# Mixture-of-experts rows: gathered once at the end, or added to their tokens tile by tile

**Trace summary.** The page is one execution under the profiler, slowest core; times in us unless marked ns, Lnnn a source line. Parts: engine busy times, 40 slices in busy tenths (PEclk is TensorE's granted clock), DMA queues, the critical chain, the costliest instruction groups (busy, mean ns, idle before and its releaser), DMA issues.

```text
span 2282.2 us, 31517 instructions
## 1 busy us (share of the span) xinstructions
PE 1917.5 (84%) x9728; PEld 822.9 (36%) x9729; DVE 1104.6 (48%) x1481; ACT 953.2 (42%) x1663; POOL 263.3 (12%) x215
## 2 busy tenths in 40 slices
PE   6799969999799675859999999999998449999980
PEld 2334423333244232323333333333332336666650
DVE  4662258775211415348777677677761301111115
ACT  3331237667311424324676577567676102112220
POOL 5042010000200203110000000000001230000005
PEclk9899979999899797968999999999999569999995
DMA  9011141001000003250000000000001710000003
GB/s 334 22 41 34 15 102 29 27 28 38 23 0 0 5 0 45 31 124 8 9 15 9 9 16 8 9 9 15 1 2 41 302 59 27 28 28 28 28 25 110
DMA packets 64104, 96.04 MB, mean 42 GB/s; under 512 B 11504, under 2 KB 56752, under 8 KB 62074
## 3 DMA queue, kind: packets, MB, share of 16 engines
q1 hardware_dynamic: 60922, 86.21, 13.1%
q0 software_dynamic: 3072, 8.39, 1.2%
HBM read 65.20 MB, written 28.97 MB: 41 GB/s over the span
## 4 chain that ended last, share of the span: by engine, by line
PE 56%; issue 7%; DVE 4%; ACT 2%; POOL 2%; DMA 1%; SPq 1%; DVEq 0%; ACTq 0%; POOLq 0%
PE ps L1159 10%; PE ps L1117 9%; PE ps L517 9%; PE ps L1807 8%; PE ps L1183 8%; PE ps L1822 5%; PE ps L1464 2%; DVE arena L1316 2%; PE ps L441 1%; PE ps L1218 1%; POOL arena L1921 1%; PE ps L1815 1%; DMA qparts<-arena 1%; ACT arena L1875 1%; PE ps L1801 1%
## 5 line engine op out<-in xcount | busy, mean ns | idle before, releaser
L1265 ACT ACTIVATE arena<-ps 128x512 f32<-128x512 f32 x1088 | 596.3, 598 | 281.1 <-PE ps L1183 280.7
L1316 DVE TENSOR_REDUCE arena<-ps 128x1 f32<-128x802 f32 (+1 forms) x512 | 498.0, 990 | 144.4 <-PE ps L1117 135.0
L517 PE MATMUL ps<-arena 128*128 (+1 forms) x832 | 383.2, 621 | 73.5 <-DVE arena L1605 23.2
L1117 PE MATMUL ps<-arena 97*128 97x401 bf16 (+2 forms) x1280 | 351.9, 358 | 47.4 <-DVE arena L1316 18.8
L1183 PE MATMUL ps<-arena 100*128 100x512 bf16 x1088 | 374.6, 386 | 5.4 <-issue 4.8
L1159 PE MATMUL ps<-arena 128*32 128x256 f32 x4352 | 348.9, 393 | 0.6 <-ACT arena L1265 0.3
L517 PEld LDWEIGHTS ps<-arena 128*128 128x128 f32 x832 | 164.1, 199 | 291.6 <-issue 291.6
L1807 PE MATMUL ps<-arena 128*128 x608 | 198.9, 470 | 29.2 <-ACT arena L1875 29.2
L1117 PEld LDWEIGHTS ps<-arena 97*128 97x128 bf16 x1280 | 96.1, 99 | 252.3 <-issue 123.5
L2002 DVE TENSOR_TENSOR arena<-ps,arena 128x352 f32<-128x352 f32 x76 | 40.0, 526 | 269.6 <-ACT arena L1882 197.5
L1313 DVE TENSOR_REDUCE arena<-ps 128x2 f32<-128x1024 f32 x128 | 154.5, 1221 | 27.7 <-PE ps L1117 27.2
(11 more groups left out here) (187 smaller groups left out, 1452.1 us busy)
## 6 DMA issues: line engine op xcount, KB each, us to landing
arena<-in_experts_w SPq DMA_DIRECT2D x8, 2176.0 KB, 17.6
arena<-qparts SPq DMA_DIRECT2D x192, 64.0 KB, 2.3
qparts<-arena SPq DMA_DIRECT2D x48, 128.0 KB, 2.0
rows_in<-arena SPq DMA_DIRECT2D x1, 5120.0 KB, 34.4
arena<-in_ctxT SPq DMA_DIRECT2D x3, 1664.0 KB, 8.7
kparts<-arena SPq DMA_DIRECT2D x24, 208.0 KB, 2.4
arena<-kparts SPq DMA_DIRECT2D x12, 416.0 KB, 14.6
arena<-rows_in SPq DMA_DIRECT2D x38, 128.0 KB, 2.1
```

Source lines behind the costliest of these rows:

```text
L517: ins = eng.matmul(out, w[:, k, m * P:(m + 1) * P], x[:, k, tok(c)], start=k == 0, stop=k == ktiles - 1)
L1117: ins = eng.matmul(slot_banks(s_static)[:, x, 0:n_keys], Qst[0:97, ring, heads[x], q * P:(q + 1) * P], Kst[0:97, at_head(ring * HG + heads ...
L1265: eng.activation(probs[:, keys_of(u, kt) % 2, h, :], ring_bank(r), ACT.Exp, bias=0.0).then_inc(ring_read.sem, 1)
L1316: eng.tensor_reduce(MX[:, par, heads[0] * QT + q, n % 2:n % 2 + 1], got, AX.XY, ALU.max).then_inc(slot_free.sem, 1)
```

**Starting point.**

| what | us |
|---|---|
| median of 3 executions | 2284.11 |
| span of the profiled execution | 2282.2 |
| busy: TensorE / VectorE / ScalarE / GpSimd | 1917.5 / 1104.6 / 953.2 / 263.3 |
| issue to landing of one store of 512 KB to `out`, median | 3.1 |
| issue to landing of one load of 128 KB from `rows_in`, median | 2.1 |
| clearing of `rows_in` (5120 KB), at the start of the kernel | 34.4 |
| VectorE's wait for the store of `mask_rows`, which SyncE issues after that clearing | 11.3, to 53.7 |
| first time-mix products of TensorE, 128 matmul records, without a break | 42.39 to 97.59 |

**Task.**

```python
logits = jnp.einsum('th,eh->te', xf, w_router)
probs = jax.nn.softmax(logits, axis=-1)
topw, topi = jax.lax.top_k(probs, 2)
topw = topw / jnp.sum(topw, axis=-1, keepdims=True)
...
gate = jax.nn.silu(jnp.einsum('th,eih->eti', xf, w_gate))
up = jnp.einsum('th,eih->eti', xf, w_up)
down = jnp.einsum('eti,ehi->eth', gate * up, w_down)
out = jnp.einsum('eth,te->th', down, combine)
...
x = _layernorm(x + out)
```

**Change tried.** Each row that is scattered gets four more words: the number of its token, the weight of the lesser expert, the difference of the two weights, and the number of its best expert. A new DRAM tensor `sums` begins as the token rows themselves. Per tile VectorE reads the words of the 128 rows and forms each row's weight, the copy out of PSUM multiplies by it, and GpSimd issues one indirect DMA that adds the 128 rows to their tokens in `sums`; each waits for the one before it. Padding rows go to 128 spare rows. At the end `sums` is loaded with four plain DMAs. The clearing of `rows_in` moves from the start of the kernel to the end of the first layer's feed-forward part, and `rows_out`, its clearing and the gathers are gone.

```diff
+ROW = D + 4
+ROW_ID, ROW_LESSER, ROW_GAP, ROW_BEST = range(D, ROW)
...
+        acc = place_of(NT, ROW)
+        acc_id = acc.bitcast(I32)
+        spare_row = f32(ffn_at, ROW)
...
-        back = f32(WA, 2, NT, D)
-        rows_in = nc.dram_tensor("rows_in", (TILES * P, D), F32, kind="Internal")
-        rows_out = nc.dram_tensor("rows_out", (TILES * P, D), F32, kind="Internal")
+        rows_id = rows.bitcast(U32)
+        rows_in = nc.dram_tensor("rows_in", (TILES * P, ROW), F32, kind="Internal")
+        sums = nc.dram_tensor("sums", (T + P, D), F32, kind="Internal")
...
-            eng.dma_start(rows_in.rearrange("(j p) d -> p j d", p=P),
-                          out_w[0][:, 0:1, :].broadcast_to([P, TILES, D])).then_inc(rows_cleared, 16)
-
-            spare = 2 * MIN_PAIRS + 4
-            eng.dma_start(rows_out.rearrange("(j p) d -> p j d", p=P)[:, spare:TILES, :],
-                          out_w[0][:, 0:1, :].broadcast_to([P, TILES - spare, D])).then_inc(rows_cleared, 16)
-            eng.wait_ge(rows_cleared, 32)
...
+            eng.wait_ge(spare_set, 2)
+            eng.dma_start(rows_in.rearrange("(j p) d -> p j d", p=P),
+                          spare_row.unsqueeze(1).broadcast_to([P, TILES, ROW])).then_inc(rows_cleared, 16)
+
+        @part("pool")
+        def _(eng):
+            x_ffn.wait_all(eng)
+            eng.memset(spare_row, 0.0).then_inc(spare_set, 1)
+            eng.wait_ge(spare_set, 1)
+            eng.iota(spare_row.bitcast(I32)[:, ROW_ID:ROW_ID + 1], [[0, 1]], base=T, channel_multiplier=1)\
+                .then_inc(spare_set, 1)
...
+            eng.wait_ge(turned_out, NT // 2)
+            eng.wait_ge(rows_cleared, 16)
+            eng.dma_start(sums[0:T, :].rearrange("(t p) d -> p t d", p=P), acc[:, :, 0:D]).then_inc(rows_cleared, 16)
+            eng.dma_start(sums[T:T + P, :], acc[:, 0, 0:D]).then_inc(rows_cleared, 16)
             eng.wait_ge(chain, CHAIN_TABLE)
-            eng.wait_ge(rows_cleared, 32)
             eng.wait_ge(scattered, 16 * 2 * NT)
 
             def load(j, u):
                 if not early(j):
                     eng.wait_ge(xt_mm, j - 1)
+                    eng.wait_ge(slot_read, j * 2 - 2)
                 eng.dma_start(rows[:, u, :], rows_in[bass.ds(j * P, P), :]).then_inc(rows_ld[u], 16)
-
-            def store(j, u):
-                eng.wait_ge(y_out, j + 1)
-                eng.dma_start(rows_out[bass.ds(j * P, P), :], y[:, u, :]).then_inc(y_stored[u], 16)
 
             load(0, 0)
 
             def step(j, u, last):
                 if not last:
                     load(j + 1, 1 - u)
-                if not first(j):
-                    store(j - 1, 1 - u)
 
             final = run_tiles(eng, step)
-            store(final, 1)
-            for u in range(2):
-                eng.wait_ge(y_stored[u], final * 8 + 8)
-            eng.sem_inc(all_stored, 1)
+            eng.wait_ge(added, final * 16 + 16)
+            for i in range(4):
+                eng.dma_start(acc[:, 4 * i:4 * i + 4, 0:D],
+                              sums[4 * i * P:(4 * i + 4) * P, :].rearrange("(t p) d -> p t d", p=P))\
+                    .then_inc(gathered[i], 16)
...
+            norm4.wait_all(eng)
+            eng.iota(acc_id[:, :, ROW_ID], [[P, NT]], base=0, channel_multiplier=1).then_inc(spare_set, 1)
+            eng.wait_ge(spare_set, 3)
             eng.wait_ge(turned_out, NT // 2)
             eng.wait_ge(chain, CHAIN_PLACES)
-            eng.wait_ge(rows_cleared, 32)
+            eng.wait_ge(rows_cleared, 16)
             for t in range(NT):
                 for r in range(2):
                     eng.indirect_dma_start(rows_in[:, :], bass.IndirectOffsetOnAxis(ap=place[:, r, t:t + 1], axis=0),
                                            acc[:, t, :], None).then_inc(scattered, 16)
-            eng.wait_ge(all_stored, 1)
-            for t in range(NT):
-                for r in range(2):
-                    eng.indirect_dma_start(back[:, r, t, :], None, rows_out[:, :],
-                                           bass.IndirectOffsetOnAxis(ap=place[:, r, t:t + 1], axis=0))\
-                        .then_inc(gathered[t // 4], 16)
+
+            def add_rows(j, u):
+                eng.wait_ge(y_out, j + 1)
+                if not first(j):
+                    eng.wait_ge(added, j * 16)
+                eng.sem_inc(may_add, 1)
+                eng.wait_ge(rows_cleared, 48)
+                eng.indirect_dma_start(sums[:, :], bass.IndirectOffsetOnAxis(ap=slot_id[:, u:u + 1], axis=0),
+                                       y[:, u, :], None, compute_op=ALU.add).then_inc(added, 16)
+
+            def step(j, u, last):
+                if not first(j):
+                    add_rows(j - 1, 1 - u)
+
+            eng.wait_ge(chain, CHAIN_TABLE)
+            add_rows(run_tiles(eng, step), 1)
...
-                eng.tensor_copy(acc[:, 2 * t:2 * t + 2, :], ps[:, 1 + t % 4, :].rearrange("p (i d) -> p i d", i=2))\
+                eng.tensor_copy(acc[:, 2 * t:2 * t + 2, 0:D], ps[:, 1 + t % 4, :].rearrange("p (i d) -> p i d", i=2))\
                     .then_inc(turned_out, 1)
             eng.wait_ge(ld_moe, 16 * 3)
+            eng.wait_ge(r_exp, 1)
+            link(eng.tensor_copy(acc[:, :, ROW_BEST], top_f[:, :, 0]))
+            link(eng.tensor_scalar(wts[:, 2, :], wts[:, 1, :], 1.0, None, ALU.add))
+            link(eng.reciprocal(wts[:, 2, :], wts[:, 2, :]))
+            link(eng.tensor_tensor(wts[:, 3, :], wts[:, 2, :], wts[:, 1, :], ALU.mult))
+            link(eng.tensor_copy(acc[:, :, ROW_LESSER], wts[:, 3, :]))
+            link(eng.tensor_tensor(acc[:, :, ROW_GAP], wts[:, 2, :], wts[:, 3, :], ALU.subtract))
...
-            eng.wait_ge(r_exp, 1)
-            link(eng.tensor_scalar(wts[:, 2, :], wts[:, 1, :], 1.0, None, ALU.add))
-            link(eng.reciprocal(wts[:, 2, :], wts[:, 2, :]))
-            link(eng.tensor_tensor(wts[:, 3, :], wts[:, 2, :], wts[:, 1, :], ALU.mult))
...
+                eng.tensor_scalar(y[:, u, :], ps[:, 7, 0:D], slot_wt[:, u:u + 1], None, ALU.mult).then_inc(y_out, 1)
+
+            def read_slots(j, u):
+                eng.wait_ge(xt_mm, j + 1)
                 if not early(j):
-                    eng.wait_ge(y_stored[u], j // 2 * 16 if isinstance(j, int) else (j - u) * 8)
-                eng.tensor_copy(y[:, u, :], ps[:, 7, 0:D]).then_inc(y_out, 1)
+                    eng.wait_ge(added, j * 16 - 16)
+                eng.tensor_scalar(slot_best[:, u:u + 1], rows[:, u, ROW_BEST:ROW_BEST + 1],
+                                  tile_expert_f[:, bass.ds(j, 1)], None, ALU.is_equal).then_inc(slot_read, 1)
+                eng.tensor_copy(slot_id[:, u:u + 1], rows_id[:, u, ROW_ID:ROW_ID + 1])
+                eng.wait_ge(slot_read, j * 2 + 1)
+                eng.tensor_scalar(slot_wt[:, u:u + 1], rows[:, u, ROW_GAP:ROW_GAP + 1], slot_best[:, u:u + 1],
+                                  rows[:, u, ROW_LESSER:ROW_LESSER + 1], ALU.mult, ALU.add).then_inc(slot_read, 1)
 
             def step(j, u, last):
                 gated_half(j, u, 0)
                 if not first(j):
                     copy_hidden(j - 1)
                 gated_half(j, u, 1)
+                read_slots(j, u)
...
-                eng.wait_ge(gathered[i], 16 * 8)
+                eng.wait_ge(gathered[i], 16)
                 for t in range(4 * i, 4 * i + 4):
-                    for r in range(2):
-                        step_of(eng.scalar_tensor_tensor(out=acc[:, t, :], in0=back[:, r, t, :],
-                                                         scalar=wts[:, 2 + r, t:t + 1], in1=acc[:, t, :],
-                                                         op0=ALU.mult, op1=ALU.add))
-                        eng.wait_ge(chain, steps[0])
-                    step_of(eng.bn_stats(stats[:, t, :], acc[:, t, :]))
+                    step_of(eng.bn_stats(stats[:, t, :], acc[:, t, 0:D]))
```

More of the change, by code:

```diff
@@ L248, in place_of @@
             return f32(e0[0] - int(np.prod(shape)), *shape)
-        acc = place_of(NT, D)
+        acc = place_of(NT, ROW)
+        acc_id = acc.bitcast(I32)
+        spare_row = f32(ffn_at, ROW)
         upper, scan_keep, row_start = place_of(P), place_of(NE * NT), place_of(TILES)
@@ L260, in decoder @@
         tile_expert, tile_pairs = place_of(TILES).bitcast(I32), place_of(1).bitcast(I32)
-        in_use = place_of(TILES // 2 - 2)
+        in_use, used = place_of(TILES // 2 - 2), place_of(1)
+        slot_best, slot_wt, slot_id = place_of(2), place_of(2), place_of(2).bitcast(U32)
         wts, stats, aggr, std = place_of(4, NT), place_of(NT, 6), place_of(NT, 2), place_of(2, NT)
-        rows, rowsT, h_rows = place_of(2, D), place_of(2, 2, P), place_of(2, FE)
+        rows, rowsT, h_rows = place_of(2, ROW), place_of(2, 2, P), place_of(2, FE)
         hiddenT, silu, y = place_of(FT, P), place_of(2, HALF), place_of(2, D)
-        back = f32(WA, 2, NT, D)
-        rows_in = nc.dram_tensor("rows_in", (TILES * P, D), F32, kind="Internal")
```

(27 more changed lines are left out.)

**Effect.** Change in run time: -1.5%.

The kernel with the change takes 2249.48 us (median of 4 runs, 2245.74 to 2252.31), the kernel before 2284.27 us (4 runs, 2283.3 to 2286.0). The ratio is 0.9846, with a 95% interval of 0.983 to 0.9863: 34.8 us less.

What follows compares the result with a forecast made beforehand. TensorE was taken to bound the expert loop, and GpSimd's row of gathers most of the 60.7 us tail. A 28 us tail saves 32.7 us, less 1.3 before the scatter: net 31 less, 2253 us, 8 in 10 between 2246 and 2262.

Steps and rivals of the forecast that it cites:

- TensorE sets the loop's pace: Expert loop: 9.58 us per tile on TensorE; three small VectorE steps and one adding DMA per tile fit beside it.
- The new tail: After the expert loop: copy, adding DMA, load of sums, statistics, scaling and store sum to 28 us, saving 32.7 us.
- The adding DMA: In the new tail: issue 1.3 us, landing 2.4 as for a gather plus an estimated 1.5 for the addition.
- The load of the sums: In the new tail: loading the first quarter of the sums takes 3.5 us.
- The statistics: In the new tail on VectorE: 16 of 0.43 us with their small steps, about 9.4 us.
- The scaling and the store: End of the new tail: final scaling 5.5 us plus reciprocals, about 6, and the last store 3.5 us.
- Six small steps ahead of the scatter: VectorE before the scatter: about 0.2 us each with their links, adding 1.3 us on the path.
- The clearing that leaves the start: Start of the kernel: frees VectorE of an 11.3 us wait, but TensorE runs without a break there; counted as nothing.
- The strongest way to the other side: Expert loop: chained adding DMAs over 9.58 us set the pace; at 11.5 us, about 73 us lost, 2326 us; slower 0.07.

**Why the prediction was right.**

**The main cause.** The kernel was 34.8 us faster because the work after the expert loop, in which TensorE has nothing left to do, fell from 60.7 to 26.2 us. GpSimd used to issue 32 gathers there one behind the other, the last of which landed at 2266.1 us; now the rows are added to their tokens tile by tile while TensorE still multiplies. With the gathers alone left out of the kernel before, it took 2259.17 us, 24.4 us less. The other 10.2 us of the tail were read by comparing that kernel's trace with the one after: VectorE's stretch up to the scaling shrank from 24.5 to 7.8 us, by 16.7 us, as its 32 additions are gone (15.3 us busy) and the statistics stand four in a row, and 6.5 us of it are given back, because an adding DMA and a load of the sums (8.4 us from the end of the last copy to VectorE's start) take longer than the old last store (2.0 us).

**TensorE sets the loop's pace, and the added work hides beside it.** Right. The prediction read 9.58 us for a tile of the kernel before, from the distance of two down products; in the kernel after the adding DMAs are 9.58 us apart too, and TensorE is busy 276.0 of 300 us where it was 275.2. VectorE's 14.7 us more and GpSimd's 49 us more in that stretch cost nothing. The busy share of the DMA engines went from 0.09 to 0.18, and cost nothing either.

**The new tail, term by term.** Forecast 28 us, measured 26.2. The adding DMA was put at 1.3 us for its issue and 3.9 from there to its landing, 2.4 as for a gather and 1.5 for the addition, which no row stood behind. Measured were 0.84 and 3.81 us. So the 1.5 was a guess that came out, by luck, within 0.1 us (3.81 less the 2.44 of a gather is 1.4), and the issue was 0.5 us too high. The load of the sums was put at 3.5 and took 3.75. The statistics were mis-sized most, 9.4 against 7.8 us: the prediction took 16 times the 428 ns of an instruction that stands alone behind the addition it depends on. Four independent ones in a row take 1.31 to 1.42 us from the first start to the last end, about 330 ns each, though one has a duration of 412 ns: they overlap. The scaling and the store were 9.5 us on both sides.

**Six small steps ahead of the scatter cost 1.3 us.** Right: from the end of the second attention to TensorE's first tile the kernel takes 93.8 us, and took 92.5.

**The clearing that leaves the start brings nothing.** Right, and tried: with it alone moved the kernel took 2284.48 us against 2283.55. VectorE then starts its first copy at 46.67 and not at 53.69 us, and waits for TensorE.

**The strongest way to the other side.** It didn't come, but it is real. The prediction said that the chained adding DMAs would set the loop's pace if one took over 9.58 us from issue to landing. One takes 3.8 us, and in a chain 4.6 from one start to the next. With the DMA issued twice for each tile, one behind the other, the kernel took 2286.16 us, all the gain gone, and with three 2457.9 us in one run. But the prediction had the limit too high: when a tile's last DMA has landed, VectorE reads row words and copies the next rows out, and only then GpSimd issues the next DMA. With two DMAs a tile, one landed at 2015.98 us and the next tile's started at 2017.92, 1.94 us later. So with one DMA a tile the limit is about 7.6 us from issue to landing (9.58 less 1.94), and at 11.5 us each, 38 tiles would lose about 147 us (38 times 11.5 + 1.94 - 9.58) and not the 73 of the prediction; both are estimates from these rows. The DMAs are chained because a token's two rows lie in two tiles, so that each DMA may add to rows of `sums` that another adds to. The Trainium skill, in "DMA: Bandwidth & Descriptors", section "Rules for kernel authors", says that an accumulating DMA reads its destination and writes it later with nothing holding the bytes in between, so that one has to wait for the earlier one's semaphore. No run here leaves that wait out, and whether it could be dropped for tiles that share no token wasn't tried.

**What stays open.** The profile of after is 2.8 us ahead of that of before at the end of the second attention, and the clearing that was moved away from the start doesn't explain it, as it changed nothing when it was moved alone. It is within what one program wanders: there, the router's constants begin to load at 1757.82 us in the kernel after, and at 1761.43 and 1759.04 us in the kernels with the adding DMA issued twice and three times, which run the same program up to that point; with the program of before it is 1760.64 and, with the gathers left out later, 1759.32. The four runs of after lie between 2245.74 and 2252.31 us with a granted clock of 0.933 down to 0.927. So the forecast of 31 us against the measured 34.8 can't be read closer than some 3 us; the tail's 34.5 less the router's 1.3 would make it 33.2.

**What to carry to other kernels.**

A phase at the end in which one engine issues small DMAs one behind the other costs its full length, and it can be moved under the loop that feeds it if each tile's DMA with all that waits for it is shorter than a tile. Count the whole ring, not the DMA alone: issue, landing, the reading of what the next one needs, and the copy that releases it. And look at how much of VectorE's work in such a tail the move takes away as well; here that was 16.7 us, of which the longer way to VectorE's start took back 6.5.

**What the runs showed of the hardware.**

An indirect DMA that adds 128 rows of 1 KB in DRAM takes 3.6 to 3.9 us from issue to landing, and 4.6 us until the next may start behind it, where the store of the same rows took 1.7 us and the last gather 2.44. The Trainium skill, in "DMA: Bandwidth & Descriptors", section "Anatomy of one DMA", fits the time of a DMA that GpSimd issues as 2.0 us plus its bytes at 436 GB/s, which gives an estimate of 2.3 us for 128 KB; the last gather's 2.44 agrees with it, the adding DMA is 1.5 us over it.

GpSimd was busy 1.56 us with each adding DMA and 0.97 us, in the mean, with a gather or a scatter of 128 rows. In the loop the DMA engines moved the same 28 GB/s as before at twice the busy share, 0.18 against 0.09. The DMA queues from 1900 to 2200 us (packets, MB, share of 16 engines), before first:

```profile
q1 hardware_dynamic: 9074, 8.26, 9.0%
```

```profile
q0 software_dynamic: 4593, 4.19, 12.5%
q1 hardware_dynamic: 4464, 4.13, 5.2%
```

The half that is now added takes 12.5% of the engines' time for 4.19 MB, and the loads 5.2% for 4.13 MB: a byte that is added in DRAM kept the DMA engines busy 2.4 times as long as a byte that is loaded. That these DMAs go to single rows isn't the reason: the 32 gathers of the kernel before did so too, and took 30.4% of the engines from 2222 to 2270 us for 4.20 MB, about 3.5 us of all 16 engines for a MB, against 3.8 for the loads and 9 for the adding DMAs. What the engines do in the additional time no view here shows.
